# Flamingo gated block: the sixth V job of the first pair of heads from slot 3 to slot 1

## What was changed

V job 5 is taken out of the list of slot 3 and made in slot 1 instead. On TensorE it stands between the scores of slot 1 and the totals of slot 0; on ScalarE its rounding comes behind tanh and exp of slot 1; on VectorE its rest comes behind the normalising of slot 0. Jobs 6 and 7 and all other pairs stay.

```diff
+V_FILL = 5
...
         def v_of(s):
-            return [B * p + b for p in range(KV // 2) for b in range(B) if 2 * B * p + V_AT[b] == s] if s >= 0 else []
+            jobs = [B * p + b for p in range(KV // 2) for b in range(B) if 2 * B * p + V_AT[b] == s] if s >= 0 else []
+            return [v for v in jobs if v != V_FILL]
...
                     if runs(s):
                         cap_and_exp(s)
+                    if s == 1:
+                        round_v(V_FILL)
...
                     if runs(s - 1):
                         normalise(s - 1)
+                    if s == 1:
+                        v_rest(V_FILL)
                     for n in q_of(s):
                         add_q(n)
...
                         score(s)
+                    if s == 1:
+                        make_v(V_FILL)
                     if runs(s - 1):
                         weigh(s - 1)
```

## The computation

```python
def _L0_xattn_ref(query, key, value, mask, Wq, Wk, Wv, Wo):
    ...
    q = (query @ Wq).reshape(b, t, h, d)
    k = (key @ Wk).reshape(b, t, kv_h, d)
    v = (value @ Wv).reshape(b, t, kv_h, d)
    q = apply_rope(q)
    k = apply_rope(k)
    q = q.reshape(b, t, kv_h, g, d)
    logits = jnp.einsum('btkgd,bTkd->bkgtT', q, k).astype(jnp.float32)
    logits = logits * ATTN_MULT
    logits = MAX_ATTN_VAL * jnp.tanh(logits / MAX_ATTN_VAL)
    logits = jnp.where(m, logits, -1e+30)
    weights = jax.nn.softmax(logits, axis=-1).astype(query.dtype)
    attn = jnp.einsum('bkgtT,bTkd->btkgd', weights, v)
    return attn.reshape(b, t, h * d) @ Wo
...
x = x + jnp.tanh(g_xattn[0]) * _L0_xattn_ref(_layernorm(x), ctx_4096, ctx_4096, mask, Wq, Wk, Wv, Wo)
x = x + jnp.tanh(g_ffn[0]) * _L0_ffn_ref(_layernorm(x), ...)   # 4-bit weights, gate/up/down, 1376 inner
```

## The kernel as it stood

| quantity | before |
|---|---|
| median of 3 runs | 771.16 us |
| the profiled execution's own time | 773.69 us |
| its span in the trace | 771.9 us |
| its mean granted TensorE clock | 0.973 of full speed |
| TensorE matmul busy | 731.7 us (95%) |
| VectorE busy | 607.2 us (79%) |
| GpSimd busy | 500.7 us (65%) |
| ScalarE busy | 426.2 us (55%) |

### Its profile

The page is one execution under the profiler, slowest core; times in us unless marked ns, Lnnn a source line. Parts: engine busy times, 40 slices in busy tenths (PEclk is TensorE's granted clock), DMA queues, the critical chain, the costliest instruction groups (busy, mean ns, idle before and its releaser), DMA issues. The chain is left out here.

```text
span 771.9 us, 11046 instructions
## 1 busy us (share of the span) xinstructions
PE 731.7 (95%) x3394; PEld 607.0 (79%) x3394; DVE 607.2 (79%) x931; ACT 426.2 (55%) x770; POOL 500.7 (65%) x379
## 2 busy tenths in 40 slices
PE   3989999999999999999999999999779789999998
PEld 3868888888888888888888888888557578888786
DVE  6688888878888887988888788888997578778521
ACT  4676666665666666566666656664443345555420
POOL 5576877777687777758777775876583376656400
PEclk9899999999999999999999999999888799999999
DMA  9321013000201300020120003003220234442011
GB/s 276 100 83 42 1 42 96 14 1 28 96 1 41 96 15 0 28 96 1 42 95 15 1 28 96 0 1 82 49 65 0 66 90 95 116 98 41 0 69 41
DMA packets 70621, 41.53 MB, mean 54 GB/s; under 512 B 23242, under 2 KB 63050, under 8 KB 70570
## 3 DMA queue, kind: packets, MB, share of 16 engines
q1 hardware_dynamic: 70570, 40.90, 18.8%
HBM read 38.77 MB, written 2.11 MB: 53 GB/s over the span
## 5 line engine op out<-in xcount | busy, mean ns | idle before, releaser
L581 POOL TENSOR_TENSOR aT_lo<-attn,aT_hi 128x512 fp32r<-128x512 f32 x64 | 83.1, 1299 | 96.0 <-ACT aT_hi L792 96.0
L55 PE MATMUL ps_o<-wo_hi,aT_hi 128*128 128x512 f32 x256 | 102.6, 401 | 0.5 <-DVE acc L1135 0.5
L55 PE MATMUL bank_q<-xT_hi,wq_hi 128*128 128x512 f32 x256 | 101.0, 394 | 1.7 <-DVE qT_lo L946 1.7
L57 PE MATMUL ps_o<-wo_hi,aT_lo 128*128 128x512 f32 x256 | 101.0, 395 | 0.0
L56 PE MATMUL ps_o<-wo_lo,aT_hi 128*128 128x512 f32 x256 | 100.8, 394 | 0.0
L56 PE MATMUL bank_q<-xT_lo,wq_hi 128*128 128x512 f32 x256 | 100.7, 393 | 0.0
L57 PE MATMUL bank_q<-xT_hi,wq_lo 128*128 128x512 f32 x256 | 100.5, 393 | 0.0
L673 ACT CAST qT_hi<-bank_q 128x512 fp32r<-128x512 f32 x64 | 37.6, 587 | 112.7 <-DVE bank_q L940 112.7
L509 POOL TENSOR_TENSOR q_sin<-q_sin,q_tab 128x512 f32<-128x512 f32 x64 | 83.3, 1301 | 19.7 <-ACT q_sin L666 18.0
L501 POOL TENSOR_TENSOR probs<-probs,keepT 128x512 f32<-128x512 f32 x64 | 83.2, 1300 | 11.5 <-ACT probs L802 11.5
L932 DVE TENSOR_TENSOR bank_q<-bank_q,q_tab 128x512 f32<-128x512 f32 x64 | 44.7, 699 | 34.6 <-ACT q_sin L666 34.6
(11 more groups left out here) (215 smaller groups left out, 2071.8 us busy)
## 6 DMA issues: line engine op xcount, KB each, us to landing
wq_raw<-in_Wq SPq DMA_DIRECT2D x32, 256.0 KB, 2.8
wo_raw<-in_Wo SPq DMA_DIRECT2D x8, 1024.0 KB, 5.5
packed<-in_gate_q SPq DMA_DIRECT2D x40, 64.0 KB, 2.3
packed<-in_up_q SPq DMA_DIRECT2D x40, 64.0 KB, 2.3
packed<-in_down_q SPq DMA_DIRECT2D x10, 256.0 KB, 3.3
acc<-in_x SPq DMA_DIRECT2D x8, 256.0 KB, 5.5
cT_raw<-in_ctx SPq DMA_DIRECT2D x8, 256.0 KB, 5.9
wk_raw<-in_Wk SPq DMA_DIRECT2D x8, 256.0 KB, 2.7
```

Source lines behind the costliest of these rows:

```text
L55: nc.tensor.matmul(out, w_hi, m_hi, start=first, stop=False)
L57: return nc.tensor.matmul(out, w_lo, m_hi, start=False, stop=last)
L581: nc.gpsimd.tensor_tensor(aT_lo[:], attn[:], aT_hi[:].bitcast(F32), ALU.subtract).then_inc(a_split, 1)
```

## On the chip

The kernel needs nearly the same time, 0.23% less.

The changed kernel takes 769.97 us (median of 20 runs) against 771.88 us of the kernel before, measured beside it (20 runs). The ratio is 0.9977, with a 95% interval of 0.9970 to 0.9983: it is 1.3 to 2.3 us faster, with 1.8 us in the middle. One of the twenty runs of the changed kernel took 3145.05 us at a mean granted clock of 0.222 and stands outside the ratio. A second comparison of the same two kernels on another occasion gave 0.9977 again (0.9967 to 0.9987).

What follows compares the result with a forecast made beforehand. The prediction took TensorE to set the time in the attention slots, the change acting where it waits. It summed 1.6 + 1.4 - 1.0 = 2.0 us of gain to 769.2 us, range 768.0 to 771.0 us.

Steps and rivals of the forecast that it cites:

- The V job in the wait: Slot 1, TensorE's 2.53 us wait before the totals of slot 0: the 1.43 us V job fits, leaving about 1.1 us.
- The clock: Totals of slot 0 to the K job: with the clock held, 5.34 us become 3.7 us, so 1.6 us go.
- Slot 3 without the V job: Slot 3 on TensorE: 1.43 us less work, but about 1.0 us of new waiting for VectorE; 0.4 us stay.
- Later slots and the feed-forward part keep their relative order and pass it on: Everything behind slot 3: the summed gain of 2.0 us carries through to the kernel's end.
- VectorE's piece of the V job: VectorE: its V piece moves from slot 3 to slot 1, where the earlier end of the weighted values makes room.
- the second term: Slot 3: the V job's absence saves 1.43 us, about 1.0 us is lost to waiting, 0.4 us stay.
- The two remaining ways in the prediction: Clock falls in slot 1 and again at slot 3's new wait, 772.4 us; or in slot 1 alone, 770.8 us.

## Afterwards

### Why the prediction was right, and where a term was off

**The main cause.** The kernel got 1.8 us faster (ratio 0.9977; the medians, 771.88 and 769.97 us, are 1.9 us apart) because TensorE's clock no longer falls in slot 1. The V job fills 1.4 us of a 2.53 us wait ahead of the totals of slot 0, where TensorE waits for VectorE's rest of the probabilities; 1.12 us stay. Behind the long wait the granted clock was 0.50 for about 3 us, and the way from those totals to the K job of slot 2 took 5.34 us; behind the short wait the clock stays at 1.00 and the way takes 3.72 us, 1.62 us less. What shows it: with twelve matmuls that nobody needs put into the wait of the kernel before, and its V job left in slot 3, the stretch took 3.72 us and the kernel was 0.6 to 2.0 us faster; with six of them 1.82 us of the wait stayed, the clock fell, and the ratio was 1.0000. With the V job in slot 1 but behind the wait, the wait was 2.52 us again, the clock fell, and the kernel was 1.0 to 2.8 us slower than before, though slot 3 had lost its V job there too.

**The V job in the wait, foretold to take 1.43 us and leave about 1.1 us: right.** Measured: 1.12 us. The 1.43 us came from the distance of two rows less 0.70 us for three score matmuls; three at 0.227 us are 0.68, but the rows of the kernel before show 0.70 us for them, so the 1.43 us stand.

**The clock, foretold at 1.6 us: right.** Measured: 1.62 us, and the stretch took 3.72 us where 3.7 were foretold. That the clock would hold was argued from one earlier place, where 1.4 us of idle had left it at 1.00. All four traces with the short wait bear this out, but the argument alone didn't make it sure: in the opening part a wait of 1.75 us was followed by a clock of 0.50 in one trace and of 1.00 in another. The slow matmuls started 0.43 us apart, the others 0.227 us. The Trainium skill, TensorE: Matmul & The Clock Gate, Part 1, says that the throttled state is the default and that activity releases it, at 1.2 and 2.4 GHz; by the granted clock, 0.50 behind idle time and 1.00 after renewed work, the trace agrees. The Trainium skill, same page, section "Wait — 56ns, not 53.3ns?", gives 426.7 ns between starts at 512 columns for the lower clock, which the 0.43 us match, and 215.7 ns for the upper one, where this kernel has 227 and the measurement decides.

**Slot 3 without the V job, foretold as 1.43 us less work and 1.0 us of new wait: right for slot 3.** VectorE's rest of the probabilities of slot 2 ended 0.55 us ahead of the totals in the kernel before, so TensorE had no more than that to win. Measured: the totals start 1.23 us behind the last score matmul (66.36 to 67.59) where 0.23 us is the usual distance, so 1.0 us later than TensorE could have (the row gives 0.84 us of it as idle), and a slot 0.44 us shorter.

**"Later slots and the feed-forward part keep their relative order and pass it on": the step that missed.** Of the 0.4 us only 0.1 got through. Slot 4 took 0.33 us longer than before (7.74 against 7.41 us between the totals of slots 2 and 3). It is bound by VectorE too. In the kernel before, the totals of slot 3 already had a wait of 0.16 us; VectorE's rest of the probabilities, in this row, ended at 78.21 and they followed at 78.32:

```profile
76.98 1.23 DVE L1115 TENSOR_TENSOR p_lo<-probs,p_hi 128x512 fp32r<-128x512 f32 x1
```

VectorE's timeline of the changed kernel shows the chain from one such rest to the next, with one gap of 0.49 us, and then two rows of ScalarE:

```profile
66.70 0.79 DVE L1119 TENSOR_TENSOR p_lo<-probs,p_hi 128x512 fp32r<-128x512 f32 x1
67.41 0.74 DVE L1139 SCALAR_TENSOR_TENSOR acc<-ps_o,tgates,acc 128x512 f32<-128x512 f32 x1
68.64 0.70 DVE L936 TENSOR_TENSOR bank_q<-bank_q,q_tab 128x512 f32<-128x512 f32 x1 [0.49 <-ACT q_sin L668]
69.25 0.68 DVE L969 TENSOR_TENSOR kT_lo<-bank_kv,kT_hi 128x512 fp32r<-128x512 f32 x1
...
70.87 0.69 DVE L1133 TENSOR_TENSOR attn<-ps_pv,r_tot 128x512 f32<-128x512 f32 x1
71.48 0.69 DVE L944 TENSOR_TENSOR bank_q<-bank_q,q_sin 128x512 f32<-128x512 f32 x1
...
73.41 0.68 DVE L950 TENSOR_TENSOR qT_lo<-bank_q,qT_hi 128x512 fp32r<-128x512 f32 x1
74.01 1.22 DVE L1119 TENSOR_TENSOR p_lo<-probs,p_hi 128x512 fp32r<-128x512 f32 x1
...
66.82 0.59 ACT L688 CAST kT_hi<-bank_kv 128x512 fp32r<-128x512 f32 x1 [1.47 <-DVE bank_kv L964]
68.02 0.58 ACT L668 COPY q_sin<-bank_q 64x512 f32<-64x512 f32 x1
```

The gap ends with a copy of ScalarE (68.02), which stands behind ScalarE's rounding of K, and that had waited for VectorE in turn. The last rest ends at 75.23 and the totals of slot 3 follow at 75.33; the scores of slot 4, too, start 0.12 us late (74.15), right behind VectorE's rest of Q, which ends at 74.09. When the V job's twelve matmuls were put back into slot 3 of the changed kernel as spare work, its wait of 0.84 us vanished, and the totals of slot 3 came 22.95 us behind those of slot 0, exactly as without them. So TensorE's 1.43 us in slot 3 were worth nothing once slot 4 was through. The slots behind it did pass on what was left: from the totals of slot 4 to those of slot 56 it is 439.37 us before and 439.36 after. For the feed-forward part this isn't shown by traces, as two traces of the kernel before differ by 2.2 us behind slot 56.

**VectorE's piece of the V job (the rest of the rounded values), foretold to find room in slot 1: off by 0.2 us, and it is where the 0.1 us come from.** The changed kernel, with the piece in slot 1, can be set against the kernel before with twelve spare matmuls, which has the piece in slot 3 and the same clock. All times count from the totals of slot 0. With the piece, VectorE's rest of slot 1's probabilities starts 0.34 us later (4.92 against 4.58 us), but this is made up in VectorE's wait for the K job: its first piece of K's rotation starts at 7.85 us in both. The rest of slot 2's probabilities still starts 0.24 us later (14.32 against 14.08 us). These 0.24 us arise in one VectorE instruction between the two, an unpacking step of the 4-bit feed-forward weights' zero points, which takes 0.58 us in place of 0.35. In the changed kernel it overlaps by 0.37 us with GpSimd's masking of the probabilities, whose chain runs 0.35 us later there; with the spare matmuls the two overlap by 0.01 us:

```profile
63.07 0.58 DVE L1067 TENSOR_TENSOR zero_nibs<-zero_words,nib 128x192 uint32<-128x192 uint32 x1
62.15 1.29 POOL L503 TENSOR_TENSOR probs<-probs,keepT 128x512 f32<-128x512 f32 x1
```
```profile
64.12 0.35 DVE L1063 TENSOR_TENSOR zero_nibs<-zero_words,nib 128x192 uint32<-128x192 uint32 x1
62.85 1.28 POOL L501 TENSOR_TENSOR probs<-probs,keepT 128x512 f32<-128x512 f32 x1
```

That the overlap makes it slower is read here and not tested. From slot 2's rest to slot 3's VectorE needs 7.31 us without the piece in slot 3 (66.70 to 74.01) and 7.65 us with it (67.51 to 75.16): 0.34 us are saved. The difference, 0.1 us, is what the changed kernel has over the one with spare matmuls (31.53 against 31.65 us to the totals of slot 4).

**The sum.** Foretold 1.6 + 0.4 = 2.0 us; the trace has 1.62 + 0.11 = 1.73 us, and the timing 1.3 to 2.3 us, which can't tell the two apart: that the second term is 0.1 and not 0.4 us is known from the traces alone. The forecast of 769.2 us started from 771.16 us, where the kernel before now has 771.88; this accounts for most of its distance to 769.97. The two remaining ways in the prediction, with the clock falling in spite of the V job, did not come about: in both traces of the changed kernel it stayed at 1.00.

### What to carry to other kernels

A wait of TensorE can cost more than its own length: look at the spacing of the matmuls behind it and at the granted clock of that window, and price both. Work moved into such a wait pays if what is left of it no longer lets the clock fall; at this place 1.12 us was short enough and 1.82 us was not, and filling it halfway gained nothing. These lengths don't carry over to another place: in the opening part of these kernels a wait of 1.75 us was followed by the slow clock in one trace and not in another. Before counting the work that leaves another slot, follow the release of the next wait through two slots, since a chain on another engine that was just in time gives back nothing of what TensorE saves.

### What the runs showed of the hardware beyond that

Between 12 and 30 us, in the opening part where all these kernels have the same program on every engine, the granted clock differed from trace to trace: 0.81 in the kernel before, in its second trace, with six spare matmuls in slot 1 and with spare matmuls in slot 3; 0.91 with twelve spare matmuls in slot 1; 1.00 in both traces of the changed kernel and with the V job behind the wait. Windows of the kernel before and of the changed kernel:

```profile
12.00:30.00 18.00, 15.30 (x75) 13.26 (x75) 13.28 (x33) 9.54 (x20) 12.03 (x11) 0.81 0.84 239
```
```profile
12.00:30.00 18.00, 15.23 (x90) 13.12 (x90) 13.22 (x33) 10.71 (x22) 12.16 (x11) 1.00 0.87 242
```

TensorE had the same wait there in both, and the clock fell around it only in the kernel before. These are the matmul that ends the wait and the windows of the wait and of the stretch behind it, of the kernel before and then of the changed kernel:

```profile
17.56 0.55 PE L55 MATMUL ps_x<-wv_hi,cT_hi 128*128 128x256 f32 x1 [1.75 <-issue]
...
15.80:17.50 1.70, 0.01 (x1) 0.00 (x0) 1.29 (x2) 1.70 (x5) 1.70 (x3) 0.73 1.11 347
17.50:20.00 2.50, 2.44 (x11) 2.47 (x12) 0.82 (x1) 1.04 (x3) 2.50 (x3) 0.50 1.11 328
```
```profile
17.50 0.36 PE L56 MATMUL ps_x<-wv_hi,cT_hi 128*128 128x256 f32 x1 [1.75 <-issue]
...
15.80:17.50 1.70, 0.00 (x0) 0.03 (x1) 1.31 (x3) 1.70 (x5) 1.70 (x3) 1.00 1.09 347
17.50:20.00 2.50, 2.50 (x17) 2.33 (x18) 1.17 (x3) 1.35 (x3) 2.50 (x3) 1.00 1.11 340
```

So the length of a single wait doesn't decide whether the clock falls. Between these two traces the totals of slot 0 start 1.25 us apart, but the clock of the opening doesn't explain that by itself: with 0.81 the wait of slot 1 ended between 52.98 and 53.63 us, with 1.00 between 52.38 and 52.99. Nor does it decide on the fall in slot 1: the kernel with the V job behind the wait had 1.00 in the opening and fell, the one with spare matmuls in slot 3 had 0.81 and did not. So two spans may differ by some microseconds for a reason that lies ahead of the change, and one has to count from a common event. Why the opening differs stays open; the change was not tried as its cause.

The same subtraction on VectorE, the rest of the probabilities, took 0.79 us in slot 2 and 1.22 us in slot 3 of the changed kernel. In slot 3 GpSimd was at work beside it throughout, in slot 2 only for the first 0.23 us:

```profile
65.64 1.29 POOL L480 TENSOR_TENSOR wq_lo<-wq_raw,wq_hi 128x512 fp32r<-128x512 f32 x1
...
73.38 1.30 POOL L583 TENSOR_TENSOR aT_lo<-attn,aT_hi 128x512 fp32r<-128x512 f32 x1 [2.15 <-ACT aT_hi L794]
74.64 1.73 POOL L480 TENSOR_TENSOR wq_lo<-wq_raw,wq_hi 128x512 fp32r<-128x512 f32 x1
```

That the two slow each other was only read here and not tested by itself. The Trainium skill, GPSIMD Engine Reference, section 1, Specifications, says that GpSimd shares its SBUF interfaces with VectorE, with contention where a VectorE instruction has two SBUF inputs, as this subtraction has; the trace agrees, with 1.22 us against 0.79.
